# Attention scores from 32-row tiles of TensorE, with parts placed from SBUF to SBUF

## The edit

The score operands lose their block-diagonal form. The operands are now stacks of 128 rows without zeros (`kst` and `qst`, six slots of one half each), and one score matmul contracts 32 rows of one of four row groups. A `st` event makes two banks of one pair of heads (row groups 0 and 1, or 2 and 3), and is issued interleaved with a `max` event of the other pair. One exponential covers a double bank of 1024 columns; the maxima still take one bank of 512 columns each. PSUM is cut anew: two double banks (`st`, projections, shifts), three single banks (maxima, fuse), one bank for `pv`. The high and low parts go to the stacks by DMA from SBUF to SBUF, with the weights' columns reordered on chip; the constant rows ("marks") are loaded into the slots at the start, in place of the zeroing of the block-diagonal operands. From the third unit on, ScalarE writes the projection a second time in full float32 and GpSimd subtracts the high part. Maxima run up to nine steps ahead of exponentials.

```diff
+RING = 3
+LEAD = 9
+def slot_of(v):
+    return RING * (v % 2) + v // 2 % RING
...
+    quads = [4 if kind_of(v) == "g" else 2 for v in range(HALVES)]
+    steps = [(v, c) for v in range(HALVES) for c in range(quads[v])]
...
+    pairs_of = lambda quad: [("max", *quad, 1), ("max", *quad, 0)]
...
+    for n, (v, c) in enumerate(steps):
+        count = min(len(steps), done + 2, n + LEAD + 1) - done
+        ahead, done = steps[done:done + count], done + count
+        couples = [("st", *steps[n + 1], pair) for pair in range(2)] if n + 1 < len(steps) else [None, None]
+        ev.append(("exp", v, c, 0))
+        if n > 0 and c == 0:
+            ev.append(("evac", v - 1))
+        ev.append(("exp", v, c, 1))
+        ev += more.pop(n, [])
+        for part in range(2):
+            ev += [couples[part]] if couples[part] else []
+            ev += [pairs_of(ahead[0])[part]] if ahead else []
+            if part == 0 and n > 0 and steps[n - 1][1] < quads[steps[n - 1][0]] - 1:
+                ev.append(("pv", *steps[n - 1], 1))
+        for quad in ahead[1:]:
+            ev += pairs_of(quad)
+        ev.append(("pv", v, c, 0))
+        if c == quads[v] - 1:
+            ev.append(("pv", v, c, 1))
...
-        qbd = [sb(f"a_qbd{i}", [P, AG, AJ, UT], F32R) for i in range(2)]
-        kst = [sb(f"a_kst{i}", [P, AG, UT], F32R) for i in range(2)]
+        qst = sb("a_qst", [P, 2 * RING, AG, HT], F32R)
+        kst = sb("a_kst", [P, 2 * RING, AG, HT], F32R)
...
-        st = [ps(f"a_st{i}", [P, 512]) for i in range(3)]
-        work = [ps(f"a_work{i}", [P, 512]) for i in range(3)]
-        pv_bank = [ps(f"a_pv{i}", [P, 512]) for i in range(2)]
+        work = [ps(f"a_work{i}", [P, 1024]) for i in range(2)]
+        single = [ps(f"a_max{i}", [P, 512]) for i in range(3)]
+        pv_bank = ps("a_pv", [P, 512])
...
+                    for n, (k, stack) in enumerate((("k", kst), ("q", qst))):
+                        sp.wait_ge(*lo_ready(u, n))
+                        for part, r in zip((("hi", "lo", "hi"), ("hi", "hi", "lo"))[n], range(3)):
+                            src = (hi if part == "hi" else lo)[k, kind_of(v)]
+                            sp.dma_start(bass.AP(*at_row(stack, r, slot), [[4 * stack_row, AJ * AD], [HT, AG], [1, HT]]).bitcast(F32),
+                                         src[:, HT * b:HT * (b + 1)].bitcast(F32)
+                                         ).then_inc(parts_placed[slot], 16)
...
+                    nc.gpsimd.tensor_tensor(lo[k, kind_of(u)][:, :], full[k][:, :], hi[k, kind_of(u)][:, :].bitcast(F32), ALU.subtract
+                                            ).then_inc(lo_later, 1)
...
+                    nc.scalar.activation(probs[n % 3][:, 1024 * pair:1024 * (pair + 1)], bank[:, :],
                                          ACT.Exp, scale=A_SCALE).then_inc(probs_ready, 1)
...
+            def score_matmul(out, left, right, v, pair, i, n, step):
+                g, at, first, width = step
+                slot = slot_of(v)
+                rows = slice(32 * (2 * pair + i), 32 * (2 * pair + i) + 32)
+                return pe.matmul(out[:, width * n:width * (n + 1)], left[rows, slot, g, at:at + P],
+                                 right[rows, slot, g, first:first + width], start=True, stop=True)
...
+                for k in range(4):
+                    for out, left, right, v, pair, i, steps, signal in tasks:
+                        if k * len(steps) % 4:
+                            continue
+                        n = k * len(steps) // 4
+                        ins = score_matmul(out, left, right, v, pair, i, n, steps[n])
+                        if n == len(steps) - 1 and signal is not None:
+                            ins.then_inc(signal, 1)
...
             def outputs(v, c, half):
+                n = first_quad[v] + c
+                pe.wait_ge(probs_ready, 2 * n + 2)
                 if c == 0 and half == 0:
+                    pe.wait_ge(v_ready, u + 1)
+                    if v >= 1:
+                        pe.wait_ge(o_evacuated, v)
```

More of the change, by code:

```diff
@@ L181, in kind_of, with placed @@
     return KINDS[v % 2]
+RING = 3
+LEAD = 9
+def slot_of(v):
+    return RING * (v % 2) + v // 2 % RING
+def placed(v):
+    n = v // (2 * RING)
+    return 16 * (6 * (n + 1) + n)
 def attention_events():
-    chunks = [8 if kind_of(v) == "g" else 4 for v in range(HALVES)]
-    banks = [16 if kind_of(v) == "g" else 8 for v in range(HALVES)]
-    maxima = lambda v: [("max", v, n) for n in range(banks[v])]
+    quads = [4 if kind_of(v) == "g" else 2 for v in range(HALVES)]
+    steps = [(v, c) for v in range(HALVES) for c in range(quads[v])]
@@ L195, in attention_events @@
     more = {}
-    add = lambda v, c, *ev: more.setdefault((v, c), []).extend(ev)
+    add = lambda n, *ev: more.setdefault(n, []).extend(ev)
+    first = [sum(quads[:v]) for v in range(HALVES + 1)]
+    early = {}
     for p in range(1, UNITS):
[L198 to L203, removed]
@@ L216, in attention_events @@
[L216 to L235, removed]
+        at = first[4 * (p - 1)]
@@ new lines, in attention_events @@
+        for n, e in ((-4, ("proj", 2 * p, "k")), (-3, ("proj", 2 * p, "q")), (-2, ("parts", 4 * p)), (-1, ("proj", 2 * p + 1, "k")),
+                     (0, ("proj", 2 * p + 1, "q")), (1, ("parts", 4 * p + 1)), (1, ("proj", 2 * p, "v")), (2, ("proj", 2 * p + 1, "v")),
+                     (3, ("parts", 4 * p + 2)), (6, ("parts", 4 * p + 3))):
+            if at + n >= 0:
+                add(at + n, e)
+            else:
+                early.setdefault(at + n, []).append(e)
+    for p in range(2, UNITS):
+        add(2 * p - 2, ("normalise", p))
+        add(2 * p - 1, ("xt", p))
@@ new lines, in attention_events @@
+    ev += pairs_of(steps[0]) + pairs_of(steps[1]) + [("minus", 0), ("shift", 0), ("parts", 2), ("parts", 3)]
+    for n in range(2, 6):
+        ev += pairs_of(steps[n]) + early.get(n - 6, []) + ([("rest",)] if n == 2 else [])
+    ev += [("st", 0, 0, 0), ("st", 0, 0, 1), ("minus", 1)]
+    add(0, ("shift", 1))
+    done = 6
+    for n, (v, c) in enumerate(steps):
[17 more added lines that the diff above has]
+            ev.append(("pv", v, c, 1))
+        for quad in ahead:
+            if quad[1] == quads[quad[0]] - 1:
+                ev.append(("minus", quad[0]))
+                more.setdefault(n + 2, []).insert(0, ("shift", quad[0]))
@@ L236, in attention_events @@
+    ev.append(("evac", HALVES - 1))
     tail = [ev_ for key in sorted(more) for ev_ in more[key]]
     last = UNITS - 1
[L239 to L243, removed]
+    before = [("next_stats", p) for p in range(last)] + [("next_norm", p) for p in range(last)]
@@ L246, in attention_stage @@
+    before += [("next_xt", p) for p in range(last)]
+    at = tail.index(("o_store", BATCHES - 1)) + 1
+    ev += tail[:at] + before + tail[at:] + [("next_stats", last), ("next_norm", last), ("next_xt", last)]
+    return ev, quads
 def attention_stage(nc, mem, dram, x_in, ln, ln_next):
[L252 to L257, removed]
+    events, quads = attention_events()
@@ L258, in attention_stage @@
+    first_quad = [sum(quads[:v]) for v in range(HALVES + 1)]
+    single_keys, keys = [], []
     for e in events:
         if e[0] == "weights":
-            keys += [("w", "g"), ("w", "l"), ("bias",)]
-        elif e[0] in ("xt", "proj", "max", "shift", "fuse", "next_xt"):
+            keys.append(("w",))
+            single_keys.append(("bias",))
+        elif e[0] == "max":
+            single_keys += [(*e, i) for i in range(2)]
+        elif e[0] == "fuse":
+            single_keys.append(e)
+        elif e[0] in ("st", "xt", "proj", "shift", "next_xt"):
@@ L267, in attention_stage @@
+    max_count = {(*e, i): 2 * n + i + 1 for n, e in enumerate(e for e in events if e[0] == "max") for i in range(2)}
     with ExitStack() as ctx:
@@ L318, in attention_stage @@
         work_mm = sem("work_mm")
+        single_mm = sem("single_mm")
         max_done = sem("max_done")
-        hi_ready, lo_ready = sem("hi_ready"), sem("lo_ready")
-        parts_stored = sem("parts_stored")
-        qk_loaded = [sem(f"qk_loaded{i}") for i in range(4)]
+        hi_ready, full_ready = sem("hi_ready"), sem("full_ready")
+        lo_first, lo_later = sem("lo_first"), sem("lo_later")
+        parts_placed = [sem(f"parts_placed{i}") for i in range(2 * RING)]
         v_ready = sem("v_ready")
@@ L343, in in_bank, with in_single @@
             eng.wait_ge(work_mm, filled[key])
-            return work[use[key] % 3]
+            return work[use[key] % 2]
+        def in_single(eng, key):
+            eng.wait_ge(single_mm, single_filled[key])
+            return single[single_use[key] % 3]
         def read(key):
@@ L350, in read, with lo_ready, sources_free, emptied @@
                 _, u, part = key
-                return {"k": (lo_ready, 2 * u + 1), "q": (lo_ready, 2 * u + 2), "v": (v_ready, u + 1)}[part]
+                if part == "v":
+                    return v_ready, u + 1
```

(159 more changed lines are left out.)

281 lines of the change are left out of this document (122 added, 159 removed).

## The program it belongs to

```python
def _mha(x, w_in, b_in, w_out, b_out, num_heads):
    q, k, v = jnp.split(x @ w_in.T + b_in, 3, axis=-1)     # 16 heads of 8
    q = q.reshape(lead + (L, num_heads, dh)) * dh ** (-0.5)
    ...
    scores = jnp.einsum('...qhd,...khd->...hqk', q, k)
    probs = jax.nn.softmax(scores, axis=-1)
    out = jnp.einsum('...hqk,...khd->...qhd', probs, v).reshape(lead + (L, E))
    return out @ w_out.T + b_out

g = _mha(x, w_in_g, b_in_g, w_out_g, b_out_g, 16)                       # over 256 tokens
l = _mha(x.reshape(Bn, 16, 16, E), w_in_l, ...).reshape(Bn, Sn, E)      # in windows of 16
return jnp.concatenate([g, l], axis=-1) @ w_f.T + b_f
```

## Baseline

| | before |
|---|---|
| median of 3 runs | 533.5 us |
| the profiled execution: its own time | 534.87 us |
| the profiled execution: span of its records | 533.1 us |
| granted TensorE clock, mean over the span | 0.873 of full speed |
| TensorE busy (matmul) | 424.4 us, 80% |
| TensorE weight loads | 255.2 us, 48% |
| VectorE busy | 303.3 us, 57% |
| ScalarE busy | 236.8 us, 44% |
| GpSimd busy | 61.7 us, 12% |
| DMA | 48.00 MB |

### Profiler output for the unedited kernel

The page is one execution under the profiler, slowest core; times in us unless marked ns, Lnnn a source line. Parts: engine busy times, 40 slices in busy tenths (PEclk is TensorE's granted clock), DMA queues, the critical chain, the costliest instruction groups (busy, mean ns, idle before and its releaser), DMA issues. The chain is left out here.

```text
span 533.1 us, 8273 instructions
## 1 busy us (share of the span) xinstructions
PE 424.4 (80%) x3008; PEld 255.2 (48%) x3008; DVE 303.3 (57%) x702; ACT 236.8 (44%) x476; POOL 61.7 (12%) x83
## 2 busy tenths in 40 slices
PE   0748889999999999999952799249999797658991
PEld 0446555657575757575431234035555464432340
DVE  7247466676667676767142274835656635442647
ACT  1210365565656565646750465763323111105455
POOL 9400000500000000000000000002360110100000
PEclk9955599999999999999985799758999967768896
DMA  6379355467765786551120300000000000003002
GB/s 192 113 233 325 109 173 147 123 133 212 196 190 113 215 199 206 108 146 44 56 93 22 81 1 2 0 1 1 0 0 2 0 1 1 1 2 79 0 1 79
DMA packets 37305, 48.00 MB, mean 90 GB/s; under 512 B 5072, under 2 KB 26192, under 8 KB 36688
## 3 DMA queue, kind: packets, MB, share of 16 engines
q1 hardware_dynamic: 37264, 47.47, 32.1%
HBM read 26.75 MB, written 19.14 MB: 86 GB/s over the span
## 5 line engine op out<-in xcount | busy, mean ns | idle before, releaser
L523 DVE TENSOR_REDUCE a_mx<-a_work 128x2 f32<-128x512 f32 (+1 forms) x192 | 124.6, 689 | 54.9 <-PE a_work L717 54.9
L602 ACT ACTIVATE a_probs<-a_st 128x512 f32<-128x512 f32 x192 | 103.5, 598 | 35.5 <-PE a_st L634 23.4
L717 PE MATMUL a_work<-a_kst,a_qbd 128*128 128x256 f32 (+1 forms) x512 | 99.1, 312 | 10.0 <-DMA a_qbd<-scratch_parts 10.0
L717 PEld LDWEIGHTS a_work<-a_kst,a_qbd 128*128 128x128 f32 x512 | 85.0, 211 | 35.3 <-issue 19.6
L634 PE MATMUL a_st<-a_qbd,a_kst 128*128 128x512 f32 x128 | 51.5, 420 | 2.2 <-ACT a_probs L602 2.1
L654 PE MATMUL a_pv<-a_probs,a_vx 128*32 128x256 f32 x512 | 40.9, 391 | 0.4 <-ACT a_probs L602 0.4
L1283 DVE TENSOR_TENSOR r_masked<-r_s,const 128x1024 f32<-128x1024 f32 x16 | 19.4, 1215 | 20.4 <-PE r_s L1405 20.4
L638 PE MATMUL a_st<-a_qbd,a_kst 128*128 128x512 f32 x64 | 29.2, 482 | 1.3 <-ACT a_probs L602 0.9
L484 POOL TENSOR_TENSOR a_o_nrm<-a_o_val,a_o_rec 128x512 f32<-128x512 f32 x8 | 10.2, 1276 | 171.2 <-DMA a_o_rec<-scratch_r 159.3
L634 PEld LDWEIGHTS a_st<-a_qbd,a_kst 128*128 128x128 f32 x128 | 23.1, 188 | 8.8 <-ACT a_probs L602 6.4
L156 PE MATMUL a_work<-const,ln_xn 128*128 128x128 f32 x32 | 7.3, 371 | 24.3 <-DVE ln_xn L142 24.3
(11 more groups left out here) (154 smaller groups left out, 658.2 us busy)
## 6 DMA issues: line engine op xcount, KB each, us to landing
a_kst<-scratch_parts SPq DMA_DIRECT2D x16, 512.0 KB, 4.5
a_qbd<-scratch_parts SPq DMA_DIRECT2D x64, 128.0 KB, 4.7
scratch_parts<-a_khi SPq DMA_DIRECT2D x16, 256.0 KB, 3.1
scratch_parts<-a_qhi SPq DMA_DIRECT2D x16, 256.0 KB, 3.7
scratch_o<-a_o_raw SPq DMA_DIRECT2D x8, 512.0 KB, 2.8
scratch_parts<-a_klo SPq DMA_DIRECT2D x8, 256.0 KB, 3.0
scratch_parts<-a_qlo SPq DMA_DIRECT2D x8, 256.0 KB, 3.9
a_o_rec<-scratch_r SPq DMA_DIRECT2D x8, 256.0 KB, 3.4
```

Of the source, the lines that this page charges most:

```text
L523: nc.vector.tensor_reduce(mx[:, AJ * qt + j:AJ * qt + j + heads, g], bank[:, :].rearrange("p (h k) -> p h k", h=heads), AX_X, ALU.max).the ...
L602: nc.scalar.activation(probs[n % 4][:, 512 * half:512 * (half + 1)], st[m % 3][:, :], ACT.Exp, scale=A_SCALE).then_inc(probs_ready, 1)
L717: ins = pe.matmul(bank[:, width * i:width * (i + 1)], q[:, g, j + i, at:at + P], k[:, g, own], start=True, stop=True)
```

## Timing with the edit

Run time went up by 6.8%.

| | before | after |
|---|---|---|
| median | 533.35 us (4 runs, 532.16 to 536.08) | 569.83 us (4 runs, 565.9 to 573.14) |
| ratio to before | | 1.068, 95% interval 1.0636 to 1.0723 |
| profiled execution: its own time, span | 534.87, 533.1 us | 565.9, 564.0 us |
| granted TensorE clock, mean | 0.873 | 0.747 |
| TensorE, VectorE, ScalarE busy | 424.4, 303.3, 236.8 us | 414.0, 288.4, 240.3 us |

What follows compares the result with a forecast made beforehand. It took TensorE as the bound in the steady stretch and expected 3.4 us a step: about 62 us less, some 12 less at the start, about 14 back, so 533 - 60 = 473 us, within 447 to 510.

Steps and rivals of the forecast that it cites:

- four 32-row matmuls run side by side: Score matmuls of the attention: four row groups overlap, 4096 columns at most 2.3 us, TensorE 3.5 us or less a step.
- 2.3 and 1.28: TensorE per four-head step: at most 2.3 us for 4096 score columns, 1.28 us for the output product.
- the 225 us counted for the 48 steps before: TensorE in the old kernel's attention: 4.7 us a step for scores and output products, 225 us in all.
- The rival of the prediction: 1024 score matmuls don't overlap, some 0.2 us each: 266 us against 225, kernel about 560 us; slower had chance 0.14.
- the step takes as long as its busiest engine: Steady attention: 3.4 us per four-head step expected between VectorE's 3.0 and TensorE's 3.5, about 62 us less over 48 steps.
- the clock stays: Attention: TensorE costs taken from a steady stretch at the full granted clock, with no term for a lower one.
- a clock that falls as matmuls become sparse: TensorE: a falling granted clock would work the same way as the rival, without its own size; slower had chance 0.14.
- fewer banks and the single output bank cost, with the last steps, some 14 us: PSUM: fewer banks, one output bank evacuated between halves, and the last maxima-free steps take about 14 us back.
- the outputs' round trip through DRAM costs nothing: Attention outputs' store and reload with denominators: the forecast's sum has no term for waits on it.
- the start gets 12 us shorter: Start of the kernel: shorter without the way through DRAM, giving some 12 us.

## Review

### Why the prediction was wrong

The main cause: the change took TensorE from being always busy to being one member of a tight chain, and the chain's waits, above all at the 16 ends of halves (a half is one sequence under one of the two kinds of attention), cost more than the faster matmuls gave. In the steady part of the attention, from the first exponential to the last evacuation, TensorE stood still for 51.0 us, where it had stood 7.4 us, and its busy time fell by only 8.6 us, from 206.6 to 198.0. It fell so little because TensorE ran at 1.2 GHz in place of 2.4 for much of that time (granted clock 0.98 of full speed before, 0.68 after; an output product of 256 columns took 515 ns in place of 391). Three edits, taken together, give the whole 36 us back: without the waits for the outputs' round trip through DRAM the kernel took 557.6 us in place of 569.8; with half of the output products also issued twice, to fill TensorE, 544.2; with the evacuation of the output bank also moved behind the second exponential of the next half, 533.7 (ratio to before 1.0018, 0.9994 to 1.0042). By the intervals of the ratios each of the three gains (12.2, 13.4 and 10.5 us) is uncertain by about 4 us, and they were made in this one order.

- **That four 32-row matmuls run side by side, at 3.5 us or less for TensorE in a step of four heads: right.** At 2.4 GHz a step took 3.15 us with scores, maxima, output products and the waits between them. The sum of the faster work was sound at the clock it was read at, but for small slips (2.3 and 1.28 make 3.6, and the 225 us counted for the 48 steps before were 214.8). The rival of the prediction, that these matmuls do not overlap and the kernel takes about 560 us, came near the measured time by luck: they do overlap.
- **That the step takes as long as its busiest engine, 3.4 us between VectorE's 3.0 and TensorE's 3.5: the step that failed most.** It would hold if each engine always had work queued ahead. With two banks for scores, three for maxima taken in twos, and one for the outputs, engines stood still for one another in many pairs and at nearly every end of a half; the mean step took 5.2 us, although a step took 4.1 us even at 1.2 GHz.
- **That the clock stays: a second step that failed.** The prediction took its prices at 1.00 and applied them to the whole attention. At 1.2 GHz a step takes 4.1 us. It named a clock that falls as matmuls become sparse, but only as an addition to its rival and without a price of its own. Issuing half of the output products twice, which adds work to TensorE and nothing else, raised the granted clock from 0.68 to 0.82 and made the kernel 14.7 us faster. In the kernel after the change the granted clock was 0.50 from 80 to 115 us, 1.00 from 120 to 145 and 0.50 again from 150 to 160. The Trainium skill ("TensorE: Matmul & The Clock Gate", section "A second HAM failure mode: psum-queue depth-cycling") tells of a kernel that cycled through PSUM banks, whose small gaps between groups of matmuls made the clock swing between the two levels. This trace agrees as far as the swing goes; that gaps are its cause is not shown here, since taking the round trip's waits away left the clock at 0.64.
- **That fewer banks and the single output bank cost, with the last steps, some 14 us: the mechanism was right, the size too small.** ScalarE waited 25.3 us ahead of the evacuations for the output products, where it had waited 0.8; moving the evacuation by one exponential was worth 10.5 us, measured with the other two edits in place. With the maxima taken over half of the columns, so that their banks come free sooner, the kernel took 554.1 and 562.0 us, some 8 to 16 us less. Whether this adds to the other gains, and what a second output bank would give, was not tried.
- **That the outputs' round trip through DRAM costs nothing: a term that the prediction left out.** ScalarE waited 18.0 us for the reload of the denominators, because the change added that wait ahead of the evacuation, and VectorE 21.9 us, where they had waited 0 and 5.5. Without both waits the kernel was 12.2 us faster.
- **That the start gets 12 us shorter: wrong.** The table for the first exponential was loaded at 55.26 us against 56.21. The parts came earlier, but ScalarE now splits the next units' projections into their parts ahead of the first exponential. TensorE's low clock there is no news (0.50 from 25 to 57 us, 0.57 before). What holds the start was not tested.

How much of each wait is itself due to the low clock is not told apart: removing the round trip's waits alone did not raise the clock (0.64), and filling TensorE alone did not remove the waits. Why TensorE stays at 1.2 GHz in stretches where the records show it busy throughout (5.00 of 5 us at 95 to 105 us) is open; issuing the score matmuls twice gave 608.6 us and a clock of 0.70, which speaks neither for nor against the 32-row form. Whether the changed kernel can pass the old one without the added work was not tried.

### What to carry to other kernels

When a change makes the bounding engine faster, as here, the hand-overs between engines can become the bound: before summing busy times, go through each engine's order at the seams (here the end of a half), with every wait that the change adds, and ask what it will stand behind when there are fewer buffers. On ScalarE an instruction that waited stood between two that could run and held up the second; moving it by one place was worth 10.5 us here. Price matmuls at both levels of TensorE's clock when a change will leave that engine idle: the level read in the old trace belongs to the old schedule.

### What the hardware showed that was not expected

Adding matmuls made the kernel faster: with half of the output products issued twice, 552 more matmuls fitted into the same 243 us (57 to 300 us), with the granted clock at 0.82 in place of 0.68. In the changed kernel TensorE was recorded busy for all of 95 to 105 us at 0.50, and the clock did not rise until 115 us.
